# The adjacency matrix of a fused GNN and attention layer arrives turned from the host and is split from its loaded tile

### Which function is being tuned?

```python
h = relu(layernorm(x))
t = einsum('bnm,bmf->bnf', adj, h)                  # layer 0
x = x + relu(t @ kernel) * row_mask(h)
h = relu(layernorm(x))                              # layer 1, 8 heads of 64
q, k, v = split(h @ W_qkv)
dots = where(m2, q k^T / 8, -big)
attn = 0.33 * softmax(dots) + 0.33 * where(m2, adj, 0) + 0.33 * exp(-where(m2, adj, big))
x = x + (attn @ v) @ W_out + b_out
```

### Which lines change?

The host hands over `adj` with its two node axes exchanged, so the loaded tile has the layout that the transposes used to make. ScalarE casts the high part from the tile in two 128x1024 pieces at the start of its body, VectorE subtracts the low part in two such pieces, the exponentials read the tile in the place where they read `f_ps` before, and the four transposes and four uses of `f_ps` are gone. The load of the next `adj` now waits for the last readers of the tile (`adj_sum`, `adj_lo`) instead of for the transposes.

```diff
@@ -49,8 +49,8 @@
 Q, K, V = 0, 1, 2
 
 
-F_ADJ, F_T, F_Y, F_H2, F_V, F_U, F_USES = 0, 4, 6, 8, 14, 22, 24
-F_PAIR = (10, 12, 18, 20)
+F_T, F_Y, F_H2, F_V, F_U, F_USES = 0, 2, 4, 10, 18, 20
+F_PAIR = (6, 8, 14, 16)
 
 
 
...
@@ -303,7 +307,8 @@
 
             def load_adj(f):
 
-                wait(sp, f_full, F_USES * (f - 1) + F_T)
+                wait(sp, adj_sum, NT * f)
+                wait(sp, adj_lo, 2 * f)
                 sp.dma_start(adj_sb[:], adj[f].rearrange("(t p) m -> p t m", p=P)).then_inc(adj_loaded, 16)
 
             def move_mask_bias(f, p):
@@ -413,19 +418,10 @@
                 pe.wait_ge(f_free[0], f_count(f, i - 1))
                 pe.wait_ge(f_free[1], f_count(f, i))
 
-            def adj_transposes(f, jt):
-                if jt == 0:
-                    pe.wait_ge(adj_loaded, 16 * (f + 1))
-                bank = f_bank(f, F_ADJ + jt)
-                for it in range(NT):
-                    last = nc.tensor.transpose(bank[:, it * P:(it + 1) * P],
-                                               adj_sb[:, it, jt * P:(jt + 1) * P], ident[:])
-                last.then_inc(f_full, 1)
-
             def adj_h1(f, ft):
 
                 if ft == 0:
-                    both_evacuated(f, F_T - 1)
+                    pe.wait_ge(adj_lo, 2 * (f + 1))
                     pe.wait_ge(h_lo, 2 * f + 1)
                 bank = f_bank(f, F_T + ft)
                 split_mm(bank, lambda a, i: h_s[:, a, i, ft * P:(ft + 1) * P],
@@ -572,8 +568,6 @@
                 pe.wait_ge(raw_loaded[0], 32)
                 pe.wait_ge(mask_cast, 1)
                 nc.tensor.transpose(m_ps[:, 0:B * NT], mask_f, ident[0:B * NT, 0:B * NT]).then_inc(mask_turned, 1)
-                for jt in range(NT):
-                    adj_transposes(0, jt)
                 adj_h1(0, 0)
                 adj_h1(0, 1)
 
@@ -648,17 +642,10 @@
                 maxima_step(b, p, 1, 5)
                 u_product(b, 1)
                 maxima_step(b, p, 1, 6)
-                if front:
-                    adj_transposes(f, 0)
                 scores(b, p, 1, 1)
-                if front:
-                    adj_transposes(f, 1)
                 attend(b, p, 0, 0)
                 attend(b, p, 0, 1)
                 maxima_step(b, p, 1, 7)
-                if front:
-                    adj_transposes(f, 2)
-                    adj_transposes(f, 3)
                 scores(b, p, 2, 0)
                 maxima_transpose(b, 1)
                 scores(b, p, 2, 1)
@@ -759,16 +746,19 @@
                 act.wait_ge(f_full, F_USES * f + i + 1)
                 nc.scalar.activation(dst, f_ps[:, i % 2, :], ACT.Copy, scale=scale, **more).then_inc(f_hi, 1)
 
-            def adj_parts(f, p, jt):
+            def adj_high(f, half):
+                act.wait_ge(adj_loaded, 16 * (f + 1))
+                jts = slice(2 * half, 2 * half + 2)
+                nc.scalar.activation(adjT[:, HI, jts, :], adj_sb[:, jts, :], ACT.Copy).then_inc(adj_hi, 1)
+
+            def adj_exponential(f, p, jt):
                 if jt == 0:
+                    act.wait_ge(adj_loaded, 16 * (f + 1))
                     act.wait_ge(par_ready, f + 1)
-                i = F_ADJ + jt
-                act.wait_ge(f_full, F_USES * f + i + 1)
-                nc.scalar.activation(adjT[:, HI, jt, :], f_ps[:, i % 2, :], ACT.Copy)
 
                 wait(act, g_lo, NT * f + jt - 1)
-                nc.scalar.activation(e_sb[:, jt % 2, :], f_ps[:, i % 2, :], ACT.Exp, scale=-1.0,
-                                     bias=par[:, p, 1, jt:jt + 1]).then_inc(f_hi, 1)
+                nc.scalar.activation(e_sb[:, jt % 2, :], adj_sb[:, jt, :], ACT.Exp, scale=-1.0,
+                                     bias=par[:, p, 1, jt:jt + 1]).then_inc(adj_exp, 1)
 
             def hi_t(f, ft):
                 split_hi(f, F_T + ft, hT[:, HI, ft, :])
@@ -835,11 +825,11 @@
 
             def first():
                 relu_norm(0, 0, 0, 0)
-                adj_parts(0, 0, 0)
-                adj_parts(0, 0, 1)
                 relu_norm(0, 0, 0, 1)
-                adj_parts(0, 0, 2)
-                adj_parts(0, 0, 3)
+                adj_high(0, 0)
+                adj_high(0, 1)
+                for jt in range(NT):
+                    adj_exponential(0, 0, jt)
 
                 act.wait_ge(raw_loaded[1], 16)
                 for kt in range(KT):
@@ -887,6 +877,9 @@
             def body(b, p):
                 f, q = b + 1, 1 - p
                 front, before = has_front(b), after_first(b)
+                if front:
+                    adj_high(f, 0)
+                    adj_high(f, 1)
                 if before:
                     hi_pair_out(b - 1, PAIRS - 1)
                 exponentials(b, 0, 0)
@@ -901,13 +894,13 @@
                 hi_u(b, 0)
                 hi_u(b, 1)
                 if front:
-                    adj_parts(f, q, 0)
-                    adj_parts(f, q, 1)
+                    adj_exponential(f, q, 0)
+                    adj_exponential(f, q, 1)
                 exponentials(b, 1, 1)
                 p_high(b, 1, 1)
                 if front:
-                    adj_parts(f, q, 2)
-                    adj_parts(f, q, 3)
+                    adj_exponential(f, q, 2)
+                    adj_exponential(f, q, 3)
                 exponentials(b, 2, 0)
                 negate_maxima(b, 1)
                 p_high(b, 2, 0)
@@ -1023,18 +1016,22 @@
                 nc.vector.tensor_copy(par[:, p].rearrange("p a t -> p (a t)"),
                                       par_all[:, f].rearrange("p a t -> p (a t)")).then_inc(par_ready, 1)
 
+            def adj_low(f, half):
+                dve.wait_ge(adj_hi, 2 * f + half + 1)
+                jts = slice(2 * half, 2 * half + 2)
+                nc.vector.tensor_tensor(adjT[:, LO, jts, :], adj_sb[:, jts, :], adjT[:, HI, jts, :],
+                                        ALU.subtract).then_inc(adj_lo, 1)
+
             def adj_parts(f, p, jt):
+                dve.wait_ge(adj_exp, NT * f + jt + 1)
+                e = e_sb[:, jt % 2, :]
+                nc.vector.scalar_tensor_tensor(e, adj_sb[:, jt, :], par[:, p, 0, jt:jt + 1], e,
+                                               ALU.mult, ALU.add).then_inc(adj_sum, 1)
+
+            def g_high(f, jt):
+                dve.wait_ge(adj_sum, NT * f + jt + 1)
                 if jt == 0:
-                    dve.wait_ge(par_ready, f + 1)
-                i = F_ADJ + jt
-                split_lo(f, i, adjT[:, LO, jt, :], adjT[:, HI, jt, :])
-                e = e_sb[:, jt % 2, :]
-                nc.vector.scalar_tensor_tensor(e, f_ps[:, i % 2, :], par[:, p, 0, jt:jt + 1], e,
-                                               ALU.mult, ALU.add).then_inc(f_free[i % 2], 1)
-
-            def g_high(f, jt):
-                i = F_ADJ + jt
-                dve.wait_ge(f_free[i % 2], f_count(f, i))
+                    wait(dve, f_full, F_USES * f)
                 nc.vector.tensor_copy(gT[:, HI, jt, :], e_sb[:, jt % 2, :]).then_inc(g_hi, 1)
 
             def lo_t(f, ft):
@@ -1159,12 +1156,14 @@
                 norm_bias(0, 0)
                 dve.wait_ge(columns_ready, 1)
                 take_par(0, 0)
+                rows_used(0)
+                h_high(0, 0)
+                adj_low(0, 0)
+                adj_low(0, 1)
                 adj_parts(0, 0, 0)
                 g_high(0, 0)
                 adj_parts(0, 0, 1)
                 g_high(0, 1)
-                rows_used(0)
-                h_high(0, 0)
                 for jt in range(2, NT):
                     adj_parts(0, 0, jt)
                     g_high(0, jt)
@@ -1237,7 +1236,12 @@
                 front, before = has_front(b), after_first(b)
                 if before:
                     divide(b - 1, HEADS - 1)
+                if front:
+                    adj_low(f, 0)
+                if before:
                     lo_pair_out(b - 1, PAIRS - 1)
+                if front:
+                    adj_low(f, 1)
                 take_maxima(b, 1, 0)
                 if before:
                     add_projection(b - 1, q, 0)
@@ -1391,9 +1395,9 @@
 
             def first():
                 norm_rstd(0, 0)
+                h_low(0, 0)
                 g_low(0, 0)
                 g_low(0, 1)
-                h_low(0, 0)
                 g_low(0, 2)
                 g_low(0, 3)
                 norm_rstd(0, 1)
@@ -1442,7 +1446,10 @@
     nc = _bacc.Bacc("TRN2", target_bir_lowering=False, num_devices=1)
     arrays, args = {}, []
     for name in _INS:
-        a = _np.ascontiguousarray(inputs[name])
+        a = inputs[name]
+        if name == "adj":
+            a = _np.swapaxes(a, 1, 2)
+        a = _np.ascontiguousarray(a)
         if a.dtype == _np.bool_:
             a = a.view(_np.uint8)
         arrays[f"in_{name}"] = a
```

More of the change, by code:

```diff
@@ L189, in gnn_kernel @@
         h_lo = sem("h_lo")
+        adj_hi = sem("adj_hi")
+        adj_lo = sem("adj_lo")
+        adj_exp = sem("adj_exp")
+        adj_sum = sem("adj_sum")
```

### What did one profiled run look like?

One profiled execution on the slowest core, in us unless ns is written; L12 is line 12 of the kernel. 1 busy time (PEld: TensorE's weight loads), 2 busy tenths in 40 slices (PEclk: granted clock), 3 DMA queues, 4 the chain that ended last, 5 costly groups with the idle time before them and its releaser, 6 DMA issues.

```text
span 1448.7 us, 31558 instructions
## 1 busy us (share of the span) xinstructions
PE 1278.8 (88%) x11929; PEld 776.5 (54%) x11929; DVE 1149.3 (79%) x1869; ACT 823.2 (57%) x1259; POOL 577.4 (40%) x316
## 2 busy tenths in 40 slices
PE   5778979988999798997889979998899989989897
PEld 3235655545566364663546645565465646646565
DVE  6768887886878867788678887888689888878975
ACT  4356575654747456474565745756366564746644
POOL 2135263351634425344253443526236353433511
PEclk9889999999999889999999989999899999999999
DMA  4221404123050230502305023140412305032220
GB/s 147 65 52 36 127 2 114 48 67 97 2 147 16 67 96 2 147 16 67 96 2 147 16 70 93 38 125 2 104 59 67 96 1 147 16 81 81 53 67 16
DMA packets 93070, 97.48 MB, mean 67 GB/s; under 512 B 9570, under 2 KB 84450, under 8 KB 92898
## 3 DMA queue, kind: packets, MB, share of 16 engines
q1 hardware_dynamic: 92898, 95.21, 24.5%
HBM read 27.86 MB, written 8.40 MB: 25 GB/s over the span
## 4 chain that ended last, share of the span: by engine, by line
PE 37%; issue 29%; POOL 17%; DVE 9%; ACT 4%; DMA 2%; SPq 0%; POOLq 0%; ACTq 0%; DVEq 0%
PE f_ps L402 19%; POOL p_s L1389 10%; PE s_ps L494 4%; PE s_ps L515 3%; PE s_ps L517 2%; POOL h_s L1373 2%; PE o_ps L402 2%; ACT p_f L822 2%; PE o_ps L535 2%; PE o_ps L539 2%; PE o_ps L537 2%; POOL rstd L1369 2%; DVE mean_rep L1060 1%; POOL gT L1377 1%; POOL x L1384 1%
## 5 line engine op out<-in xcount | busy, mean ns | idle before, releaser
L1389 POOL TENSOR_TENSOR p_s<-p_f,p_s 128x1024 f16<-128x1024 f32 x168 | 364.9, 2176 | 582.3 <-ACT p_s L829 447.5
L1097 DVE TENSOR_REDUCE maxima<-s_ps 128x2 f32<-128x1024 f32 x256 | 307.1, 1217 | 51.4 <-PE s_ps L494 51.3
L822 ACT ACTIVATE p_f<-s_ps 128x1024 f32<-128x1024 f32 x256 | 259.6, 1020 | 83.9 <-PE s_ps L517 46.7
L402 PE MATMUL f_ps<-hT,wqkv 128*128 128x512 f16 x768 | 208.0, 424 | 67.0 <-DVE slab L1018 56.9
L535 PE MATMUL o_ps<-vh,p_s 128*128 128x65 f16 x2048 | 212.0, 196 | 22.6 <-issue 13.0
L539 PE MATMUL o_ps<-vh,p_s 128*128 128x65 f16 x2048 | 212.1, 196 | 9.4 <-issue 9.4
L535 PEld LDWEIGHTS o_ps<-vh,p_s 128*128 128x128 f16 x2048 | 190.8, 99 | 55.0 <-issue 38.3
L515 PE MATMUL s_ps<-qa,ka 128*128 128x512 f16 x512 | 200.5, 392 | 18.2 <-ACT p_f L822 11.8
L537 PE MATMUL o_ps<-vl,p_s 128*128 128x64 f16 x2048 | 211.9, 195 | 0.0
L829 ACT ACTIVATE p_s<-p_f 128x1024 f16<-128x1024 f32 x192 | 200.9, 1056 | 11.8 <-PE o_ps L539 5.2
L517 PE MATMUL s_ps<-qb,km 66*128 66x512 f16 x512 | 200.3, 391 | 0.0
(11 more groups left out here) (89 smaller groups left out, 2004.5 us busy)
## 6 DMA issues: line engine op xcount, KB each, us to landing
adj_sb<-in_adj SPq DMA_DIRECT2D x16, 1024.0 KB, 5.6
qa<-slab SPq DMA_DIRECT2D x128, 128.0 KB, 2.4
ka<-slab SPq DMA_DIRECT2D x128, 128.0 KB, 2.4
xin<-in_x SPq DMA_DIRECT2D x16, 512.0 KB, 3.9
km<-slab SPq DMA_DIRECT2D x64, 128.0 KB, 2.4
qm<-slab SPq DMA_DIRECT2D x64, 128.0 KB, 2.3
qb<-slab SPq DMA_DIRECT2D x64, 128.0 KB, 2.4
out<-x SPq DMA_DIRECT2D x16, 512.0 KB, 2.8
```

The costliest lines, as they stand in the source:

```text
L402: last = nc.tensor.matmul(dst, lhs(a, i), rhs(c, i), start=open_group and n == 0, stop=close_group and n == len(steps) - 1)
L822: nc.scalar.activation(p_f[:, half, :].rearrange("p (k n) -> p k n", k=2), s_ps[:, half], ACT.Exp, scale=DH ** -0.5).then_inc(s_free[half], 1)
L1097: nc.vector.reduce_max(maxima[:, 4 * g + j // 2, its], s_ps[:, j % 2], AX_X).then_inc(s_free[j % 2], 1)
L1389: nc.gpsimd.tensor_tensor(p_s[:, h % 2, half, LO, :], p_f[:, half, :], p_s[:, h % 2, half, HI, :], ALU.subtract).then_inc(p_lo[half], 1)
```

### How fast was the old version?

| | |
|---|---|
| median of the runs | 1446.2 us |
| span of the profiled execution | 1448.7 us |
| TensorE busy | 1278.8 us, 88% |
| VectorE busy | 1149.3 us, 79% |
| ScalarE busy | 823.2 us, 57% |
| GpSimd busy | 577.4 us, 40% |
| matmuls of the transposes of `adj` (L421) | 37.8 us busy, x256 |
| casts of `adj` from `f_ps` on ScalarE (L767) | 38.1 us busy, x64 |
| its exponentials (L770) | 43.8 us busy, x64 |
| low parts of `adj` on VectorE (L1017) | 43.7 us busy, x64 |

### Faster or slower?

Change in run time: +15.6%.

The changed kernel took 1675.29 us (median of 4 runs, 1659.45 to 1676.55) against 1445.53 us before (4 runs): 1.1557 times as long, 95% interval 1.1507 to 1.1607. It is slower, as forecast, but by 230 us and not by 140, and lies outside the range that was given.

The account below looks back on a forecast made before the run. The prediction took TensorE (88% busy) to bound the kernel inside a batch and ScalarE the seam between batches. Its terms, +178, -48 and +10 us, made 1446 + 140 = 1586 us, range 1545 to 1618.

Parts of the forecast that it names:

- the wait: Seam between batches: ScalarE's first copies wait for the late adj load, nearly all shifting the program; 14 x 12.7 = +178 us.
- The restart after the pause: TensorE after each seam's pause: starts again at a lower granted clock; estimated at +0.7 x 14 = +10 us.
- the removed transposes: TensorE inside a batch: 16 fewer transposes and the f_ps ring's waits save 3 us per batch; 16 x 3 = -48 us.

### Why the direction was right and the size was not

**The main cause.** The changed kernel took 1675.29 us where the kernel before took 1445.53, because ScalarE was made to ask for the next adj at the head of its batch list, while SyncE issued that load as the last transfer of the batch before, behind 14 moves. ScalarE waited 14 times for it, 236.1 us in all; the stretch from the move of the first maxima to ScalarE's copy of the last head pair grew from 6.76 to 20.37 us on average, 14 x 13.61 = 191 us of the 225 between the two profiled spans. Two runs show that this is the cause. With that wait alone added to the kernel before, it took 1622.41 us against 1444.69 (1.1405 times, interval 1.127 to 1.154). With the changed kernel's load issued ahead of the moves and nothing else altered, it took 1424.97 us. The prediction said that ScalarE would stand still at each such seam between two batches until the late load had landed, and that nearly all of this would shift the program. This step held, place and mechanism: 12.7 us per seam were forecast and 13.61 measured. That two seams of fourteen gave the size to 7% was partly luck. In the kernel before they took 5.47 and 11.33 us from that move to that copy, 8.40 on average where the fourteen average 6.76, and the second is the longest of all; the prediction's own moments for the copy put the same stretch after the change at 19.6 and 22.5 us, 21.1 on average where 20.37 was measured, and the two errors partly cancel. The Trainium skill's page "DMA: Bandwidth & Descriptors", section "Rules for kernel authors", has the rule that this breaks: issue the DMA early, compute, and wait for its semaphore late. The traces agree: issued 12 us ahead of its use instead of 11 us behind the moment at which ScalarE is free, the same load is no longer waited for.

**The restart after the pause was mis-sized.** The prediction gave 0.7 us per seam to TensorE's lower clock after a pause. From ScalarE's copy of the last head pair to the store of the batch the changed kernel takes 17.54 us against 15.60: 1.94 us, 27 us in all instead of 10. The timeline of TensorE in the changed kernel at the end of a pause, and the same products a little later:

```profile
697.01 2.74 PE L407 MATMUL o_ps<-wo,oT 128*128 128x256 f16 x12 [15.44 <-DVE oT L1125]
...
701.54 1.47 PE L407 MATMUL o_ps<-wo,oT 128*128 128x256 f16 x12
```

Twelve products take 2.74 us at first and 1.47 later. TensorE did nothing from 681.6 to 697.0 us; from 697.0 to 701.5 its granted clock is 0.51, the lower level of 1.2 GHz, and from there to the store it is 1.00, the level of 2.4 GHz. From the move of the first maxima to the store the granted clock is 0.77 at this seam and 0.82 at the next (1.00 and 0.88 in two seams of the kernel before). The three groups of matmuls in those 4.5 us took 2.74, 1.06 and 1.31 us where groups of the same form and number take 1.47, 0.60 and 0.82 at the higher level, 2.2 us more by this estimate, which would be enough for the whole growth. The kernel before with the wait alone, which has no new pieces, shows nearly the same growth there (17.26 us), so it comes in the main from the pause and not from the pieces; how much of it is the clock and how much the order in which the engines come back was not separated.

**Most of the gain did not come; this is the step that failed most.** The prediction held that TensorE, 88% busy, bounds the inside of a batch, and took 3 us per batch, 48 us, for the removed transposes. With the early load, 16 transposes per batch were put back on TensorE in their old places (33.6 us of matmuls): the stretch in which they stand, from the store to the move of the second maxima, took 10.55 us with them and without them, and the medians of the whole kernel were 1424.14 and 1424.97 us. They are free where they stand. What the changed kernel does save in that stretch is 1.16 us per batch (11.71 to 10.55), and it is saved with the spare transposes too, so it comes from what left with the old ones (casts out of PSUM, the uses of `f_ps`) and not from TensorE's time. The timeline of TensorE in the changed kernel shows it idle right behind the place:

```profile
719.09 0.38 PE L513 MATMUL s_ps<-qb,km 66*128 66x512 f16 x1
720.84 0.28 PE L497 MATMUL m_ps<-ident,maxima 128*16 128x128 f32 x1 [1.37 <-DVE maxima L1094]
```

It waits for VectorE's maxima of the last half head. In the kernel before, two of the four rounds of transposes ran just ahead of that point; the same three steps there, and then the kernel with the early load and the spare transposes:

```profile
625.11 0.60 PE L494 MATMUL s_ps<-km,qm 65*128 65x512 f16 x2 [0.73 <-ACT p_f L822]
625.55 1.04 PE L421 MATMUL f_ps<-ident,adj_sb 128*128 128x128 f32 x8
...
627.60 0.28 PE L501 MATMUL m_ps<-ident,maxima 128*16 128x128 f32 x1
```

```profile
705.09 0.60 PE L493 MATMUL s_ps<-km,qm 65*128 65x512 f16 x2
705.53 1.04 PE L422 MATMUL m_ps<-ident 128*128 128x128 f32 x8
...
707.29 0.28 PE L500 MATMUL m_ps<-ident,maxima 128*16 128x128 f32 x1
```

The last of these steps comes 7.73 us behind the store in the changed kernel, 7.73 us with the spare transposes as well, and 8.94 us in the kernel before. There TensorE had waited 0.73 us for ScalarE, whose list then had casts of adj (0.60 us each) ahead of the copy that TensorE wanted; that these casts are the 1.16 us is likely and was not tested alone. Across the rest of the batch the changed kernel's profile is 1.43 us slower per batch than the kernel before, but the two kernels with the early load read 54.38 and 53.11 against 53.45, so that term wanders from one execution to the next and nothing is built on it.

**The sum.** Forecast: +178 for the wait, +10 for the restart, -48 for the removed transposes, in all +140. Measured between the spans: +191 for the wait, +27 for the restart, +7 for all the rest, in all +225. Of the 85 us that were missing, 13 belong to the wait, 17 to the restart and 55 to the last term: 48 us of gain were counted, the stretch of the transposes gave 16 of them (14 x 1.16), and 20 us in the rest of the batch and 4 at the two ends, whose cause was not traced, took more than that back. Without that gain the forecast's own sum is 1634 us, above the end of its range at 1618: the range held no case without it.

### What carries over to other kernels?

A read moved to an earlier place in an engine's list is also a new deadline for the transfer behind it: look up where that transfer stands in its queue, and move it too. A transpose, or any work, taken off the busiest engine is worth only what that engine is waited for at that place; 88% of the span says nothing about one stretch, and the row that shows what its next instruction waited for does. When a pause is added to all engines at once, add the slower first microseconds of TensorE behind it.

### What did the runs show of the hardware?

VectorE's sum into `e_sb` reads adj from SBUF now and no longer from PSUM, and the mean of one went from 741 ns (longest 743) to 1147 ns (median 748, longest 2301). VectorE's and GpSimd's timelines in the changed kernel, in that order:

```profile
722.57 2.29 DVE L1028 SCALAR_TENSOR_TENSOR e_sb<-adj_sb,par,e_sb 128x512 f32<-128x512 f32 x1 [0.24 <-ACT e_sb L760]
724.79 3.14 DVE L1105 TENSOR_TENSOR p_s<-p_f,p_s 128x1024 f16<-128x1024 f32 x1
```

```profile
721.74 2.58 POOL L1377 TENSOR_TENSOR h_s<-h_f,h_s 128x1024 f16<-128x1024 f32 x1
724.27 2.57 POOL L1393 TENSOR_TENSOR p_s<-p_f,p_s 128x1024 f16<-128x1024 f32 x1
```

Each of the two VectorE instructions ends only after the GpSimd instruction beside it (724.86 after 724.32, 727.93 after 726.84); the second is of a kind whose median is 1.22 us. The Trainium skill's page "SBUF — State Buffer", section "SBUF: two separate sides", says that a VectorE operation with two SBUF inputs and a GpSimd operation that reads SBUF exclude each other for the whole instruction. These rows agree with it. These sums took 72.2 us where they took 47.4, which is 24.8 of the 53.1 us by which VectorE's busy time grew (1149.3 to 1202.4); and the run with the early load, which has these long instructions too (longest 2299 ns), shows that it did not make the loss.
